# Self-attention in a fused perceiver layer: other PSUM banks and another VectorE order in the first and last steps, and the middle steps written out

### Which function is being tuned?

```python
x = x + xattn(layernorm(x), ctx, mask, Wq, Wk, Wv, Wo)
x = x + attn(layernorm(x), wq, wk, wv, wo)
x = x + ffn(layernorm(x), w_router, W1, b1, W2, b2)

def attn(x, wq, wk, wv, wo):
    q, k, v = heads(x @ wq), heads(x @ wk), heads(x @ wv)
    q, k = rope(q), rope(k)
    scores = jnp.einsum('hbqd,hbkd->hbqk', q, k) * hd ** -0.5
    attn = softmax(jnp.where(causal, scores, -jnp.inf), axis=-1)
    o = jnp.einsum('hbqk,hbkd->hbqd', attn, v)
    return merge(o) @ wo
```

### What was edited?

It gives the values' projection of tiles 1 and 2 the banks 1 and 2 in place of bank 3, with the waits that go with them. On VectorE it moves the transposes in step 1 ahead of the rotation, and the low half of the output weights, the layer norm's shifts of two tiles and the router's dot products behind other work. On ScalarE it moves the exponential of tile 13 behind two copies of the next step, and in the last step VectorE's sum of tile 14 comes before its mask of tile 15. The loop over steps 4 to 11 becomes eight steps written out.

```diff
@@ -1133,6 +1133,10 @@
                                         stop=(k == DT - 1 and i == PRODUCTS - 1))
             return ins
 
+        def values_bank(t):
+
+            return (1, 1, 2, 3)[t] if isinstance(t, int) and t < 3 else 3
+
         def project_values(pe, b, ph):
 
             pair, e = ph // 2 % 2, ph % 2
@@ -1250,6 +1254,8 @@
                 pe.wait_ge(s3_xl, min(tokens, G) if isinstance(t, int) else tokens)
                 pe.wait_ge(s3_rq, 2 * t + 4)
                 at_least(pe, s3_x, t - 2)
+                if isinstance(t, int) and t == 2:
+                    pe.wait_ge(s3_v, t + 1)
                 project_pair(pe, bank[2], pair, w_h, w_l, (0, 1)).then_inc(s3_Q, 1)
             if scores_sooner:
                 pe.wait_ge(s3_aq, 2)
@@ -1282,10 +1288,15 @@
                     pe.wait_ge(s3_wd, 1)
                 pe.wait_ge(s3_od, t - 1)
                 output_projection(pe, par).then_inc(s3_Wo, 1)
-            pe.wait_ge(s3_rk, min(2 * t + 6, 2 * G) if isinstance(t, int) else 2 * t + 6)
-            project_values(pe, bank[3], ph + 1).then_inc(s3_V, 1)
+            if isinstance(t, int) and t == 1:
+                pe.wait_ge(s3_rq, 2 * t + 6)
+            elif not (isinstance(t, int) and t == 0):
+                pe.wait_ge(s3_rk, min(2 * t + 6, 2 * G) if isinstance(t, int) else 2 * t + 6)
+            if isinstance(t, int) and t == 0:
+                pe.wait_ge(s3_v, 1)
+            project_values(pe, bank[values_bank(t + 1)], ph + 1).then_inc(s3_V, 1)
             if has(t - 1):
-                pe.wait_ge(s3_v, t)
+                pe.wait_ge(s3_v, t + 1 if isinstance(t, int) and t == 1 else t)
                 at_least(pe, s3_od, t - 1)
                 if has(t + 4):
                     pe.wait_ge(s3_xl, t + 5)
@@ -1325,13 +1336,14 @@
             if has(t):
                 act.wait_ge(s3_V, t + 1)
                 at_least(act, s3_PV, t - 1)
-                copy(v_s[:, par, :], bank[1 if isinstance(t, int) and t == 0 else 3]).then_inc(s3_v, 1)
+                copy(v_s[:, par, :], bank[values_bank(t)]).then_inc(s3_v, 1)
             if has(t - 2):
                 at_least(act, s3_Wo, t - 3)
                 act.wait_ge(s3_PV, t - 1)
                 src, high, _ = o_block(par)
                 copy(high, src).then_inc(s3_oa, 1)
             if isinstance(t, int) and t == G - 2:
+                act_exponential(act, t - 1, 1 - par)
                 split_high(act, 0, 0)
                 act.wait_ge(s3_K, G)
                 act_normalize(act, 1)
@@ -1365,7 +1377,7 @@
                 copy(high, src).then_inc(s3_oa, 1)
             if has(t + 4):
                 act_x(act, t + 4, ph, bank[0])
-            if has(t) and not (isinstance(t, int) and t == G - 2):
+            if has(t) and not (isinstance(t, int) and t >= G - 3):
                 act_exponential(act, t, par)
             if isinstance(t, int) and t == G - 4:
                 act.wait_ge(s3_wd, 1)
@@ -1512,22 +1524,15 @@
             scores_sooner = isinstance(t, int) and t < 2
             if has(t - 2):
                 dve_o(dve, t - 2, par)
+            if scores_sooner and has(t - 1):
+                dve_squares(dve, t - 1, 1 - par)
             if units(t):
                 rotate_low(dve, t)
             if scores_sooner:
                 dve_masked(dve, t, par)
                 dve_max3(dve, t, par)
-            if has(t - 1):
+            elif has(t - 1):
                 dve_squares(dve, t - 1, 1 - par)
-            if isinstance(t, int) and t == 1:
-                shifts(dve, slice(G - 2, G), 2)
-            if isinstance(t, int) and t == 2:
-                dve.wait_ge(s3_wa, 1)
-                dve.tensor_tensor(ow_l[:], ow_r[:], ow_h[:].bitcast(F32), ALU.subtract).then_inc(s3_wd, 1)
-            if isinstance(t, int) and t == G - 3:
-                dve.wait_ge(s4_c, 16 * 7)
-                for n in range(CH - 1):
-                    dve_dot(dve, n)
             if has(t + 4):
                 dve_x(dve, t + 4, ph, bank[0])
             if units(t):
@@ -1535,6 +1540,12 @@
             if not scores_sooner:
                 dve_masked(dve, t, par)
                 dve_max3(dve, t, par)
+            if isinstance(t, int) and t == 1:
+                shifts(dve, slice(G - 2, G), 2)
+            if isinstance(t, int) and t == G - 3:
+                dve.wait_ge(s4_c, 16 * 7)
+                for n in range(CH - 1):
+                    dve_dot(dve, n)
             if isinstance(t, int) and t == G - 4:
                 dve_deviations(dve, FIRST, 0)
             if has(t - 2):
@@ -1547,6 +1558,9 @@
                 if has(t - 2):
                     next_stats(dve, t - 2)
                 dve_sum(dve, t, par)
+            if isinstance(t, int) and t == 1:
+                dve.wait_ge(s3_wa, 1)
+                dve.tensor_tensor(ow_l[:], ow_r[:], ow_h[:].bitcast(F32), ALU.subtract).then_inc(s3_wd, 1)
 
         def pool_subtract(pool, t, par):
 
@@ -1578,12 +1592,7 @@
 
         def steps(eng, step, end):
 
-            for t in range(4):
-                step(eng, t, t)
-            with eng.Fori(1, G // 4 - 1) as h:
-                for i in range(4):
-                    step(eng, 4 * h + i, i)
-            for t in range(G - 4, end):
+            for t in range(end):
                 step(eng, t, t % 4)
 
         KB = 1024
@@ -1904,8 +1913,8 @@
                 dve.wait_ge(s3_Wo, tile + 1)
                 dve.tensor_tensor(one_tile(tile), place, one_tile(tile), ALU.add).then_inc(s3_x, 1)
 
+            dve_sum(dve, LAST - 1, 1 - PAR)
             dve_masked(dve, LAST, PAR)
-            dve_sum(dve, LAST - 1, 1 - PAR)
             dve_o(dve, LAST - 2, PAR)
             dve_max3(dve, LAST, PAR)
             for n in range(CH, 2 * CH):
```

### What does the profiler show before the change?

The page is one execution under the profiler, slowest core; times in us unless marked ns, Lnnn a source line. Parts: engine busy times, 40 slices in busy tenths (PEclk is TensorE's granted clock), DMA queues, the critical chain, the costliest instruction groups (busy, mean ns, idle before and its releaser), DMA issues.

```text
span 1221.3 us, 32858 instructions
## 1 busy us (share of the span) xinstructions
PE 1192.2 (98%) x12316; PEld 943.4 (77%) x12316; DVE 770.7 (63%) x1839; ACT 624.6 (51%) x1234; POOL 587.4 (48%) x317
## 2 busy tenths in 40 slices
PE   7999999999999999999999999989999988999998
PEld 6877777777777777777777777878888877888786
DVE  4256756666666666765775664567778889637513
ACT  6456656566566556655665656631322247334231
POOL 6922443524425334244253359356666754664561
PEclk9999999999999999999999999999999999999999
DMA  7145555455455555555555542200001112232231
GB/s 286 36 136 136 149 140 159 125 136 152 129 143 138 132 146 135 131 147 135 141 137 138 154 126 81 65 10 19 20 19 24 37 33 83 93 101 84 88 136 70
DMA packets 87885, 132.71 MB, mean 109 GB/s; under 512 B 20369, under 2 KB 24721, under 8 KB 87825
## 3 DMA queue, kind: packets, MB, share of 16 engines
q1 hardware_dynamic: 81632, 123.22, 36.0%
q10 hardware_dynamic: 6192, 8.66, 2.9%
HBM read 61.28 MB, written 4.19 MB: 54 GB/s over the span
## 4 chain that ended last, share of the span: by engine, by line
PE 91%; DVE 4%; issue 2%; ACT 1%; POOL 1%; DMA 1%; SPq 0%; POOLq 0%; DVEq 0%; ACTq 0%
PE psum L218 43%; PE psum L2190 7%; PE psum L1826 7%; PE psum L1132 6%; PE psum L236 5%; PE psum L247 5%; PE psum L292 4%; PE psum L1121 3%; PE psum L874 3%; PE psum L1152 3%; PE psum L1208 1%; PE psum L1165 1%; DMA tok<-in_x 1%; PE psum L278 1%; PE psum L1145 1%
## 5 line engine op out<-in xcount | busy, mean ns | idle before, releaser
L417 DVE CUSTOM_DVE_ANT_0 prob<-psum,mbias 128x512 f32<-128x512 f32 x256 | 165.4, 684 | 202.5 <-PE psum L236 199.1
L335 ACT ACTIVATE prob<-prob,nmx 128x512 f32<-128x512 f32 x256 | 182.7, 714 | 102.1 <-DVE nmx L417 71.2
L341 ACT ACTIVATE prob<-prob,rinv 128x512 f32<-128x512 f32 x256 | 176.3, 712 | 0.0
L440 DVE STREAM_TRANSPOSE blocks<-prob 128x512 f32<-128x512 f32 x240 | 163.2, 699 | 12.5 <-ACT prob L341 12.5
L595 POOL TENSOR_SCALAR ctx_a<-ctx_r 128x1536 fp32r<-128x1536 f32 x16 | 65.5, 4094 | 212.8 <-DMA ctx_r<-in_ctx 180.1
L595 POOL TENSOR_SCALAR ctx_b<-ctx_r 128x1536 fp32r<-128x1536 f32 x16 | 65.5, 4092 | 190.5 <-PE psum L218 150.3
L366 ACT ACTIVATE V<-psum 128x512 f32<-128x512 f32 x120 | 71.7, 598 | 166.0 <-PE psum L218 166.0
L218 PE MATMUL psum<-ctx_b,wk_h 128*128 128x512 f32 x384 | 127.3, 398 | 0.0
L218 PE MATMUL psum<-ctx_a,wk_h 128*128 128x512 f32 x384 | 126.7, 398 | 0.0
L218 PE MATMUL psum<-wv_h,ctx_b 128*128 128x512 f32 x384 | 124.8, 391 | 0.2 <-DVE K L432 0.2
L218 PE MATMUL psum<-wv_h,ctx_a 128*128 128x512 f32 x384 | 124.2, 390 | 0.2 <-DVE K L432 0.2
(11 more groups left out here) (249 smaller groups left out, 2848.0 us busy)
## 6 DMA issues: line engine op xcount, KB each, us to landing
turned<-blocks SPq DMA_DIRECT2D x840, 64.0 KB
ctx_r<-in_ctx SPq DMA_DIRECT2D x32, 768.0 KB
w_r<-in_L_ffn_W SPq DMA_DIRECT2D x64, 256.0 KB, 2.8
turned<-blocks ACTq DMA_DIRECT2D x120, 64.0 KB
xres<-in_x SPq DMA_DIRECT2D x16, 256.0 KB
pX<-squares SPq DMA_DIRECT2D x52, 64.0 KB, 2.0
out<-tok SPq DMA_DIRECT2D x13, 256.0 KB, 3.1
tok<-in_x SPq DMA_DIRECT2D x3, 1024.0 KB, 11.8
```

The lines of the kernel that those rows point to most:

```text
L335: act.activation(prob[:, r, :], prob[:, r, :], ACT.Exp, bias=nmx[:, r:r + 1], scale=-1.0, accum_out=rsum[:, r:r + 1]).then_inc(s_ex, 1)
L341: act.activation(prob[:, r, :], prob[:, r, :], ACT.Copy, scale=rinv[:, r:r + 1]).then_inc(s_pn, 1)
L417: dve.tensor_tensor_reduce(prob[:, r, :], S_bank[r], mbias[:, b, :], 1.0, 3.0e38, ALU.add, ALU.min, nmx[:, r:r + 1]).then_inc(s_mx, 1)
L440: dve.transpose(blocks[q % 2][:, :, r, :, :].rearrange("p g k n -> p k g n"), prob[:, r, :].rearrange("p (k g n) -> p k g n", g=4, n=HD)). ...
```

### How fast was the old version?

| what | before |
|---|---|
| median of the runs | 1224.96 us |
| the profiled execution, its own time | 1223.1 us |
| its span in the profile | 1221.3 us |
| TensorE busy (PE) | 1192.2 us, 98% |
| VectorE, ScalarE, GpSimd busy | 63%, 51%, 48% |
| TensorE's share of the chain that ended last | 91% |
| one values' projection in step 2, in the chain | 2.73 us, 12 products |
| ScalarE's copy of the values of tile 2 | 0.60 us, from 827.14 us |

### Did it help?

The edit saved 0.74% of the run time.

| what | before | after |
|---|---|---|
| median of the runs | 1224.77 us (1224.33 to 1225.62) | 1215.87 us (1214.71 to 1216.55) |
| the profiled execution, its own time | 1223.1 us | 1215.57 us |
| its span in the profile | 1221.3 us | 1213.8 us |
| TensorE busy | 1192.2 us | 1191.7 us |
| one values' projection in step 2, in the chain | 2.73 us | 2.73 us |

The changed kernel takes 8.9 us less: a ratio of 0.9926, with a 95% interval of 0.9908 to 0.9943. The two profiled executions differ by 7.5 us only, because that of before was 1.7 us quicker than the median of its kernel.

The account below looks back on a forecast made before the run. TensorE was taken to bound the stage, so only its idle or slow time could be won. First steps 5.8 us net, middle 0.5 us and last steps 2.8 us sum to 9.1 us, giving 1216 us; range 1212.5 to 1220.

Parts of the forecast that it names:

- Waits removed in the first steps: Values' projection waits in steps 0, 1 (1.43, 3.81 us), step 2's low-weights wait (0.98 us), slow products (1.54 us) all go.
- What the first steps give back: Step 2's first projection waits 0.8 us for ScalarE's copy out of bank 2; the sixth transposition loses about 1.2 us.
- The other term given back: Sixth transposition: may be held up about 1.2 us by the 2.52 us subtraction before VectorE's work on tile 0's output.
- The middle: Loop of the middle steps: its turn shows 0.37 us, perhaps 0.5 us with its entry, to be won.
- The strongest way to the other side: Eight written-out steps each stall TensorE about 1.5 us fetching instructions: 12 us lost against 8.6 won, 1228 us; slower 0.03.
- The last steps: TensorE's waits for mask (1.55 us) and probabilities (2.34 us): 3.5 of 3.89 us go, 2.8 us after a possible loss.
- the loss: Before the FFN: a fifth of the 3.5 us won in the last steps may be lost, leaving 2.8 us.

Follow-up runs that it names:

- exponential later: The changed kernel with ScalarE's exponential of tile 1 moved behind its two copies of step 2: 1214.97 us, ratio 0.9924.
- old order: The changed kernel with VectorE's transposes in step 1 behind rotation, mask and maximum again: 1217.76 us, ratio 0.9945.
- bank 3: The changed kernel with tile 2's values in bank 3 again, with the old wait and without the wait for bank 2: 1218.39 us, ratio 0.9953.

### Why was the prediction right?

The forecast was 1216 us, 9.1 us less than before; measured were 1215.87 us, 8.9 us less (ratio 0.9926, 0.9908 to 0.9943).

**The main cause.** TensorE bounds the self-attention, and in its first two steps it stood still until VectorE had read a PSUM bank that the values' projection was to fill. With other banks, and with VectorE's transposes ahead of its rotation, mask and maximum, those waits of 1.43 and 3.81 us are gone from the trace, and so are 1.54 us by which the products behind the second had been slow. The changes of the first steps alone, in the kernel before, took it from 1224.88 to 1219.45 us. The changes of the last steps alone brought 1221.19 us, and writing the loop out alone 1224.04 us, a ratio of 0.9994 whose interval (0.9985 to 1.0004) includes no change at all. 5.4, 3.7 and 0.8 us add up to 9.9 us, which agrees with the 8.9 us of all together within the intervals.

**Waits removed in the first steps: right.** The forecast took away 1.43, 3.81 and 0.98 us of waits and 1.54 us of slow products behind the second, 7.76 us. All four are gone from the trace of the changed kernel. That the free bank needs the new order only for a timely reader was too simple: with the new order but the old bank the wait of step 1 is 3.73 us; with the new bank but the old order that wait is gone, yet TensorE waits 2.15 us for the DMAs of the late transposes instead. In the profile the first stretch, from the first product of step 0 to the values' projection of step 2, is 39.00 us before and 34.73 us changed; it is 36.19 us with the new order alone and 36.45 us with the new bank alone. So the largest wait that was removed, 3.81 us with slow products behind it, brought only 1.46 us net through its bank, because of what the next paragraph tells.

**What the first steps give back: the term that was mis-sized.** The forecast priced ScalarE's copy of the values out of bank 2 at 0.60 us and some signalling, 0.8 us in all. In the changed kernel TensorE waited 2.50 us for it, and the 36 products behind the wait took 6.05 us in place of 4.51 us, at a mean granted clock of 0.72 (the share of TensorE's full speed that the throttle gave it). I had looked at how long the copy takes and not at what stands ahead of it on its engine: the exponential of tile 1, which waits for GpSimd's subtraction and begins at 820.39 us. With that exponential moved behind the copies the wait is 0.84 us and the products are quick again. The other term given back, 1.2 us at the sixth transposition, did not show in the changed kernel, because TensorE came there late anyhow; with the exponential moved it shows, with 1.08 us. So the two terms that I had, 0.8 and 1.2 us, were right for a kernel that was not the one at hand: in that variant the stretch is 6.13 us shorter than before, where the forecast said 5.8 us, and in the changed kernel it is 4.27 us shorter. In the profiled execution of the first steps' changes alone it is 5.81 us shorter, and that this meets the forecast is luck: the 2.43 us wait for the copy stood there in place of the two terms, 2.0 us together, and the products behind it happened to run at full clock.

**The middle: right, and small.** Forecast 0.5 us, measured 0.71 us in the profile from step 2 to step 11 (123.50 to 122.79 us), 0.77 us with the loop alone written out. The strongest way to the other side, eight steps that each stall TensorE for about 1.5 us while new instructions come, did not happen, and no row had given that price: the chain runs through these steps without a piece of issue, although the instruction queue moved 0.77 MB in place of 0.67 MB.

**The last steps: right in kind, the size between two measures.** Forecast 2.8 us; measured 2.38 us in the profile, from step 11 to the FFN's first product (60.36 to 57.98 us), and 2.49 us there with these changes alone, but 3.7 us (2.3 to 4.7) by the medians of the kernel with these changes alone. The wait of 1.55 us for the mask went as forecast. The 2.34 us for the probabilities fell to 0.19 us, but the sum that makes them early makes the last mask late, and the router's second gather waits 1.34 us for it; another 0.33 us goes into a wait for the router's diagonal. So the loss was there, as the forecast guessed, but within these steps and not on the way to the FFN: from its first product to the end both kernels take 199.2 us. What can make the medians larger: in the profiled execution of before the products behind the 2.34 us wait ran at full clock, while in that of the kernel with the loop alone written out the same wait was followed by slow ones, and its last steps took 1.25 us more. A change that removes the wait would save these 1.25 us too, in the executions that have them. That most executions of before have them is not shown, since only one was profiled.

**The total.** By the profiled executions the parts won 7.36 us (4.27, 0.71 and 2.38 us) where the forecast had 9.1 us. That the medians are 8.9 us apart lies partly in the execution that was profiled before: it took 1223.1 us where the median is 1224.77 us. The forecast read its waits from that execution, so a hit within 0.2 us is partly luck: in the profile the first steps fell 1.5 us short of their forecast, and the median execution of before took 1.7 us more than the one that was read.

### What carries over to other kernels?

When a bank is swapped to end a wait for one engine, ask who reads the new bank, and what stands ahead of that reader on its own engine; the length of the read alone is not the price. A wait ends only if everything that ended just behind it moves as well: here bank and order changed together, and either alone left TensorE a wait of 2.15 us or more for the next-latest thing. And count a wait on TensorE with the products after it, which may run slowly for some us.

### What did the runs show of the hardware?

After a wait TensorE's clock was sometimes lowered, and not always after the same wait. The stretches of products right behind a wait, for the kernel before, the changed one, the one with the first steps alone, and the one with the loop alone written out (stretch, us, busy us of each engine, mean granted clock, DMA share, GB/s):

```profile
821.77:826.04 4.27, 4.27 (x20) 2.96 (x27) 1.29 (x2) 0.00 (x0) 3.94 (x3) 0.67 0.07 15
1009.10:1012.80 3.70, 3.70 (x20) 2.96 (x20) 3.70 (x7) 2.54 (x5) 2.22 (x1) 1.00 0.37 138
```

```profile
822.08:828.13 6.05, 6.05 (x38) 6.05 (x39) 5.38 (x8) 1.05 (x2) 4.96 (x3) 0.72 0.01 3
```

```profile
822.75:827.29 4.54, 4.54 (x38) 4.54 (x39) 4.51 (x7) 1.04 (x2) 4.46 (x2) 1.00 0.01 4
```

```profile
1010.50:1014.86 4.36, 4.36 (x21) 3.14 (x27) 3.37 (x7) 2.72 (x5) 1.17 (x1) 0.61 0.06 23
```

The first line follows a wait of 3.81 us: a granted clock of 0.67. The second follows one of 2.34 us: full clock. The changed kernel had 0.72 behind 2.50 us, the kernel with the first steps alone full clock behind 2.43 us, and the one with the loop written out 0.61 behind the same 2.34 us that cost nothing before. So an idle time of 2.3 to 2.5 us lowered the clock in some executions and not in others, for 1.4 to 1.6 us of extra time when it did; in the self-attention the waits of 3.7 to 3.8 us were followed by slow products in each of the four profiled executions that had one, and those of 0.8 to 1.6 us that stood alone in none. In the kernel with a wait of 2.15 us and, after 0.9 us of work, one of 0.84 us, the 36 products took 7.18 us, at 0.58.

The slow products did not begin at the end of the wait. Behind the 3.81 us in the kernel before, TensorE's timeline has six products 0.23 us apart before they come 0.43 us apart:

```profile
822.34 0.39 PE L1121 MATMUL psum<-av_h,x3b_l 128*128 128x512 f32 x1
822.57 0.40 PE L1121 MATMUL psum<-av_h,x3b_h 128*128 128x512 f32 x1
...
823.70 0.63 PE L1121 MATMUL psum<-av_l,x3b_h 128*128 128x512 f32 x1
824.13 0.63 PE L1121 MATMUL psum<-av_h,x3b_l 128*128 128x512 f32 x1
```

The Trainium skill says in "TensorE: Matmul & The Clock Gate", Part 1, that the gate on TensorE's clock has two states, 1.2 and 2.4 GHz, and none between. The trace agrees: the distance of these products nearly doubles in one step, and a mean of 0.67 is a stretch partly at either level.

What this leaves for timing: one profiled execution prices a wait of 2.3 to 2.5 us at either of its two costs, and the runs of a kernel that has such a wait spread more. The four kernels with one (before, changed, first steps alone, loop alone) spread by 1.8 to 2.9 us over 4 to 20 runs; the four without one (last steps alone, exponential later, old order, bank 3) by 0.6 to 1.2 us over 4 to 10 runs. That the clock makes this difference is likely and not shown, since only one execution of each was profiled.
